# Constant rows of a two-layer cross-attention: added four head slots at a time on GpSimd, with the bias splits ahead of the adds

### What is the reference?

```python
def _cross_attention(q_in, kv_in, wq, bq, wk, bk, wv, bv, wo, bo, bias_k, bias_v):
    qh = (q_in @ wq + bq).reshape(b, q_len, H, K)            # H = 16, K = 128
    kh = (kv_in @ wk + bk).reshape(b, t, H, K)
    vh = (kv_in @ wv + bv).reshape(b, t, H, K)
    kh = jnp.concatenate([kh, jnp.broadcast_to(bias_k, (b, 1, H, K))], axis=1)
    vh = jnp.concatenate([vh, jnp.broadcast_to(bias_v, (b, 1, H, K))], axis=1)
    logits = jnp.einsum('bqhk,bthk->bhqt', qh, kh) / scale
    weights = jax.nn.softmax(logits, axis=-1)
    ctx = jnp.einsum('bhqt,bthk->bqhk', weights, vh).reshape(b, q_len, H * K)
    return ctx @ wo + bo                                     # D = 256
...
    x = res + _cross_attention(layer_norm(x), ctx, ...)      # twice
```

### What was edited?

A second buffer, `wide` (128x1024), takes the products of a layer's first group directly; the products of the other three groups go to `bvw` and are added to `wide` in one instruction each. At the end of a layer `fold_rows` adds the upper two head slots of `wide` to the lower two (128x512), and then adds those two to `rowc`. `R` waits for the folds. In the order of GpSimd's program, each group's `split_bias` stands ahead of its `adds`, and `fold_rows(1)` follows the last of them.

```diff
+FOLDS = 3
...
+        wide = sb("wide", [P, GH, D], c=part1)
...
             def products(g):
                 w_in(pool, g, "o")
-                wait(pool, "rowc_done", GH * g)
-                nc.gpsimd.tensor_tensor(bvw[:], wring(g, "o").rearrange("p (h d) -> p h d", d=D),
+                first = g % NG == 0
+                wait(pool, "folded_done", FOLDS * (g // NG))
+                if not first:
+                    wait(pool, "wide_done", g - g // NG - 1)
+                nc.gpsimd.tensor_tensor(wide[:] if first else bvw[:], wring(g, "o").rearrange("p (h d) -> p h d", d=D),
                                         const("biasv", g * GH, (g + 1) * GH).unsqueeze(2).broadcast_to([P, GH, D]), ALU.mult
                                         ).then_inc(sem("bvw_done"), 1)
-            def adds(g, half=None):
+            def adds(g):
                 pool.wait_ge(sem("bvw_done"), g + 1)
-                for h in range(GH) if half is None else range(half * GH // 2, (half + 1) * GH // 2):
-                    wait(pool, "rowc_done", GH * g + h)
-                    nc.gpsimd.tensor_tensor(rowc[:, g // NG], rowc[:, g // NG], bvw[:, h], ALU.add
-                                            ).then_inc(sem("rowc_done"), 1)
+                nc.gpsimd.tensor_tensor(wide[:], wide[:], bvw[:], ALU.add).then_inc(sem("wide_done"), 1)
+
+            def fold_rows(layer):
+                row = rowc[:, layer]
+                pool.wait_ge(sem("wide_done"), (NG - 1) * (layer + 1))
+                nc.gpsimd.tensor_tensor(wide[:, 0:2], wide[:, 0:2], wide[:, 2:4], ALU.add).then_inc(sem("folded_done"), 1)
+                for k in range(2):
+                    pool.wait_ge(sem("folded_done"), FOLDS * layer + 1 + k)
+                    nc.gpsimd.tensor_tensor(row, row, wide[:, k], ALU.add).then_inc(sem("folded_done"), 1)
...
-            products(0); adds(0); products(1); adds(1, 0); split_bias(1); adds(1, 1); products(2); adds(2); split_bias(2)
-            products(3); adds(3); split_bias(3); products(4); adds(4); split_bias(4); products(5); adds(5); products(6)
+            products(0); products(1); split_bias(1); adds(1); products(2); split_bias(2); adds(2)
+            products(3); split_bias(3); adds(3); fold_rows(0); products(4); split_bias(4); products(5); adds(5); split_bias(5)
             root(1)
-            split_bias(5); adds(6); products(7); split_bias(6); adds(7); split_bias(7)
+            products(6); adds(6); split_bias(6); products(7); split_bias(7); adds(7); fold_rows(1)
             low_weights(0, (0,))
...
             def R(layer):
-                pe.wait_ge(sem("rowc_done"), GH * NG * (layer + 1))
+                pe.wait_ge(sem("folded_done"), FOLDS * (layer + 1))
```

### What did one profiled run look like?

The page is one execution under the profiler, slowest core; times in us unless marked ns, Lnnn a source line. Parts: engine busy times, 40 slices in busy tenths (PEclk is TensorE's granted clock), DMA queues, the critical chain, the costliest instruction groups (busy, mean ns, idle before and its releaser), DMA issues.

```text
span 168.6 us, 3013 instructions; the slowest of 8 cores (164.1 to 168.6 us)
## 1 busy us (share of the span) xinstructions
PE 151.0 (90%) x1122; PEld 115.8 (69%) x1122; DVE 103.4 (61%) x211; ACT 84.2 (50%) x155; POOL 74.2 (44%) x97
## 2 busy tenths in 40 slices
PE   6697886999999996999977989969998999989993
PEld 2354564587788865779867469949986675746992
DVE  0542483328984569899686555557888875315841
ACT  3034234333635161654749169944888668363520
POOL 4305666887848983620460790033998000010000
PEclk9999999999999999999997599999999999999999
DMA  4799999999999749999200000000000000000001
GB/s 78 253 313 334 322 294 338 335 331 327 320 296 270 264 111 313 258 336 299 84 0 0 0 0 0 4 0 0 0 0 2 4 0 4 2 0 0 4 0 62
DMA packets 6642, 23.43 MB, mean 139 GB/s; under 512 B 739, under 2 KB 1763, under 8 KB 5988
## 3 DMA queue, kind: packets, MB, share of 16 engines
q1 hardware_dynamic: 6628, 23.24, 43.8%
HBM read 22.98 MB, written 0.26 MB: 138 GB/s over the span
## 4 chain that ended last, share of the span: by engine, by line
PE 46%; issue 17%; POOL 17%; DVE 6%; DMA 6%; ACT 4%; SPq 2%; POOLq 1%; DVEq 0%
PE ps L457 39%; DMA rowc<-in_bo 6%; POOL w_lo L357 5%; POOL rowc L383 5%; POOL bvw L374 3%; PE ps L569 2%; DVE hT_lo L1142 1%; SPq L299 1%; ACT Kst L989 1%; PE ps L525 1%; PE ps L487 1%; ACT gT L984 1%; PE ps L522 1%; DVE pn L1108 1%; DVE pT_lo L1085 1%
## 5 line engine op out<-in xcount | busy, mean ns | idle before, releaser
L383 POOL TENSOR_TENSOR rowc<-rowc,bvw 128x256 f32<-128x256 f32 x32 | 24.5, 767 | 2.3
L374 POOL TENSOR_TENSOR bvw<-ring,consts 128x1024 f32<-128x1024 f32 x8 | 15.2, 1901 | 7.1 <-DMA ring<-in_wo 6.0
L457 PE MATMUL ps<-ring,ctxT 128*64 128x256 f32 x128 | 15.7, 383 | 1.4 <-DMA ring<-in_wk 1.4
L357 POOL TENSOR_TENSOR w_lo<-ring,w_hi 128x2048 fp32r<-128x2048 f32 x3 | 13.7, 4577 | 5.9 <-ACT w_hi L945 5.7
L349 POOL TENSOR_TENSOR rstd<-vareps,mhalf 128x2 f32<-128x2 f32 x4 | 2.8, 708 | 30.6 <-DVE vareps L1283 20.4
L1255 DVE TENSOR_REDUCE mx<-ps 128x2 f32<-128x640 f32 x16 | 13.0, 823 | 1.8 <-PE ps L457 1.3
L457 PE MATMUL ps<-warm 128*128 128x512 bf16 x42 | 12.9, 456 | 1.3 <-POOL warm L336 1.3
L457 PEld LDWEIGHTS ps<-ring,ctxT 128*64 128x64 f32 x128 | 9.1, 136 | 6.5 <-issue 2.0
L457 PE MATMUL ps<-VW_hi,pT_hi 128*128 128x256 f32 x32 | 10.1, 316 | 1.4 <-DVE pT_lo L1085 1.4
L906 ACT ACTIVATE fold_raw<-ps 128x514 f32<-128x514 f32 x8 | 4.8, 597 | 12.5 <-PE ps L457 12.5
L1026 ACT ACTIVATE plat<-ps 128x512 f32<-128x512 f32 x16 | 8.7, 595 | 4.5 <-PE ps L457 4.5
(11 more groups left out here) (177 smaller groups left out, 421.9 us busy)
## 6 DMA issues: line engine op xcount, KB each, us to landing
ring<-in_wq SPq DMA_DIRECT2D x8, 514.0 KB, 20.0
ring<-in_wk SPq DMA_DIRECT2D x8, 512.0 KB, 19.9
ring<-in_wv SPq DMA_DIRECT2D x8, 512.0 KB, 19.6
ring<-in_wo SPq DMA_DIRECT2D x8, 512.0 KB, 19.1
ring<-in_wmlp SPq DMA_DIRECT2D x4, 1024.0 KB, 12.1
l1w<-in_l1w SPq DMA_DIRECT2D x1, 1024.0 KB, 12.6
rows_bc<-in_rows SPq DMA_DIRECT2D x4, 128.0 KB, 11.8
x_sb<-in_x SPq DMA_DIRECT2D x1, 256.0 KB, 3.8
```

The costliest lines, as they stand in the source:

```text
L357: nc.gpsimd.tensor_tensor(w_lo[n][:, W_HALF[half]], w_full[n][:, W_HALF[half]], w_hi[n][:, W_HALF[half]].bitcast(F32), ALU.subtract).then_ ...
L374: nc.gpsimd.tensor_tensor(bvw[:], wring(g, "o").rearrange("p (h d) -> p h d", d=D), const("biasv", g * GH, (g + 1) * GH).unsqueeze(2).broa ...
L383: nc.gpsimd.tensor_tensor(rowc[:, g // NG], rowc[:, g // NG], bvw[:, h], ALU.add).then_inc(sem("rowc_done"), 1)
L457: return pe.matmul(o, w, r, start=start, stop=stop, **k)
```

### How fast was the old version?

| | before |
|---|---|
| time, median of 3 (lowest to highest) | 180.69 us (180.18 to 180.74) |
| profiled execution: span of its slowest core | 168.6 us |
| profiled execution: spans of all cores | 164.1 to 168.6 us |
| TensorE matmul busy | 151.0 us, 90% |
| VectorE busy | 103.4 us, 61% |
| ScalarE busy | 84.2 us, 50% |
| GpSimd busy | 74.2 us, 44% |

### What happened to the run time?

Run time went up by 2.6%.

| | before | after |
|---|---|---|
| time, median of 6 (lowest to highest) | 180.64 us (180.03 to 181.28) | 185.05 us (184.03 to 185.64) |
| ratio, 95% interval | | 1.0261 (1.0226 to 1.0296) |

The change costs 4.4 us, 2.6%.

What follows compares the result with a forecast made beforehand. Through the two attention layers TensorE's nearly gapless program was taken as the bound, GpSimd mattering only where TensorE reaches unfinished work. +2.2 - 0.4 = +1.8 us gave 182.5 us, range 181.6 to 183.4 us.

Steps and rivals of the forecast that it cites:

- The late row: End of layer two: last split, wide add, fold and row adds end at 81.9 us; TensorE, there at 79.70 us, waits 2.2 us.
- The rival: End of layer two: wide adds at about half the cost per element, fold ending near 79.7 us, 180.2 us; no separate chance.
- mostly where GpSimd had slack: GpSimd's adds in both layers: some 2 to 3 us less work per layer, mostly where TensorE was not waiting for it.
- The earlier splits: Bias splits before layer two's last: TensorE's 0.38 us wait at 35.59 us should come back, a gain of 0.4 us.

### Why was the prediction right in direction and too small?

**The main cause.** The change makes the kernel 2.6% slower (180.64 to 185.05 us) through two places, each shown by a run that mends it alone. At the end of layer two TensorE waits for the constant row, which the new order finishes too late; with the row's matmuls moved behind the last group's logits and value folds, the kernel took 182.35 us. In layer one the long GpSimd instructions hold up VectorE's probability products, and TensorE waits for what follows from them; with layer one's adds and fold cut into 256-element instructions it took 182.97 us. With both it took 180.09 us, a ratio of 0.9986 (0.9951 to 1.0021) to the kernel before.

In what follows, "the slowest core" is that of the kernel after or of a second profile of the unchanged kernel; both have a mean granted clock of 0.841, where the profile that the prediction was read from had 0.98 or more on every core.

**The late row: right in its mechanism and nearly in its size.** The prediction said that the last split, now ahead of the adds, can't start before ScalarE's fold output is there, and that wide add, fold and two row adds behind it would keep TensorE waiting for 2.2 us. Measured: 1.96 us on the slowest core, 2.60 us on a core at full clock. Of its terms, the 512-element fold was put too low (1.2 us; it took 1.60 to 1.74 us), and the wide add was right (2.3 us; 2.37 us). The rival was that wide adds run at half the price and TensorE does not wait. With the wide add and the fold halved, the prediction's own terms give 80.1 us for the last row add, and not 79.7 us; at 2.37 us for a wide add it did not come about.

**What the wait costs besides: missing from the sum.** The prediction moved everything behind the wait by the wait itself. On the slowest core TensorE's granted clock fell to 0.50 after it, and the 26 matmuls that follow took 5.70 us where they took 4.14 us before: another 1.56 us. With the row's matmuls moved back the wait is gone, the clock stayed at 0.81, and they took 4.47 us. The fall does not come with every such wait: a core that waited 1.96 us too kept 0.81 and took 4.42 us, 1.28 us less.

**The step that failed: "mostly where GpSimd had slack".** The prediction counted GpSimd's instructions only by when their results are needed. It saved GpSimd time, as forecast (74.2 to 69.8 us busy), but fewer, longer instructions on GpSimd are not harmless to VectorE. In layer one two probability products took 2.85 and 2.32 us, and each ended 0.55 us after the GpSimd instruction that was running (a wide add of 2.36 us, a product of 1.89 us); in the kernel before they took 0.69 and 1.24 us. Priced at nothing, this came through to TensorE as 2.10 us on the slowest core, between its turns of the bias columns of groups 3 and 4 (13.78 us against 11.68 us), and as 3.3 to 3.5 us on cores at full clock (13.34 to 13.35 us against 9.86 to 10.04 us). With layer one's adds and fold cut short it is 11.67 us on the slowest core. Before, the four short adds, 0.77 us each on average, left gaps in which VectorE could go ahead. The order has a part in it too: GpSimd now stands still for 3.68 us until the split's input is there, and the wide add and the fold behind it fall together with these products, where before GpSimd was idle when the first began. How much long adds would cost in the old order was not measured. The Trainium skill, in "SBUF — State Buffer", section "SBUF: two separate sides", describes this as an exclusive lock on a shared port pair, held for a whole instruction, which a VectorE instruction with two SBUF inputs needs when GpSimd reads SBUF. The trace agrees: the products, with two SBUF inputs, ended 0.55 us after GpSimd's instruction, whatever its length, and instructions with an input in PSUM kept their 0.68 to 0.70 us.

**The earlier splits: no gain to be seen.** They were to give back 0.4 us, a wait of 0.38 us in the profile that the prediction was read from. TensorE indeed no longer waits for a split after 30 us, but in the second profile of the unchanged kernel it waits for one on none of the eight cores from 20 us on, those at the lower clock included, so there it had nothing to get back. With both losses mended the time is that of the kernel before within the interval.

**The sum.** Forecast: +2.2 - 0.4 = +1.8 us. Measured on the slowest cores: +2.10 us in layer one, +1.96 us of waiting for the row, +1.56 us of slower matmuls behind it, 5.6 us in all; the two spans (183.1 and 178.4 us) differ by 4.7 us, since the profiled core of the kernel after reached the turn of group 3's bias columns 1.08 us earlier (41.75 us against 42.83 us), and the rest of the program, outside the two stretches, took 0.16 us more. That lead is probably not the change's: the slowest cores with one or both of the mending edits, whose splits stand in the same order, reached this point at 42.22, 42.55 and 42.91 us.

### What carries over to other kernels?

Before GpSimd instructions are merged into longer ones, look at which VectorE instructions run beside them: one that reads two SBUF tiles may have to wait for the longest of them, so the length of an instruction counts, and not GpSimd's busy time alone. When work is reordered so that one result comes sooner, look up the reader of the result that comes later and the moment at which the other engine reaches it: here the reader could be moved as easily as the work. And a wait of TensorE is not to be priced at its own length only, since the clock can fall behind it: here, on the slowest core, that cost 1.28 us on top of a wait of 1.96 us.

### What was not expected of the hardware?

In these profiles some cores run for most of the span at a granted clock of 0.81 (mean 0.83 to 0.85) and the others at 0.98 or more. In the kernel after it is cores 2, 3, 6 and 7, two on each die; the difference in span is about 12 us (170.2 to 171.3 us against 181.0 to 183.1 us). With the row's matmuls moved back and layer one's adds cut short it was all of one die (177.7 to 178.0 us) and none of the other (163.6 to 164.8 us). The Trainium skill, in "TensorE: Matmul & The Clock Gate", section "Part 1: The HAM clock gate", speaks of a limiter that takes a whole die to 13/16 of the clock; 0.81 is that share, but in the kernel after two cores of each die were spared, so here the measurement differs from "a whole die".

The fall to 0.50 after the wait for the row does not happen on all cores. In the kernel after, core 4 waited 2.60 us, kept a mean clock of 1.00, and its 26 matmuls took 3.76 us; cores 0, 1 and 5 waited as long, and theirs took 5.18 to 5.41 us. Of the cores at 0.81, four out of ten fell in the two profiles that have the wait (the kernel after, and the one with layer one's adds cut short), and none out of twelve in this stretch of the three that do not have it. So on such cores the fall came only with the wait, but not with each one; what else decides stays open. It is not peculiar to the change either: in the second profile of the unchanged kernel the four cores at full clock fell to 0.50 around TensorE's later waits of 0.6 us for `pn` and 1.41 us for `pT_lo`; the other four had the 1.41 us alone and stayed at 0.81.

The hold-up works both ways. In the unchanged kernel the first probability product began ahead of GpSimd's product, which then took 2.18 us instead of 1.89 us; with the fold cut in two, its second half met the second probability product and took 1.22 us, the first half 0.72 us.
